# Graph attention and its FFN on one core: a seam without zeroing, a row list in two halves, a flag through TensorE and four output places

## The chip, the cores and the metric

One core of one Trainium2 chip runs the whole kernel. The time is device microseconds of one execution; several are run, and the median counts. The kernel before took 1850.45 us (three runs, 1841.69 to 1850.93).

## The reference, cut to what matters

`x` has 8192 rows of 256, `adj` is 8192 x 8192 with some nine entries above zero in a row (a diagonal always among them). H = 8 heads, G = 64 slices.

```python
# graph attention
h = (x @ W.T).reshape(n, H, D)
attn = s_src[:, None, :] + s_dst[None, :, :] + adj[:, :, None] * We[:, 0] + be
attn = softmax(leaky_relu(where(adj > 0, attn, -inf), 0.2), axis=1)
x1 = einsum('ijh,jhd->ihd', attn, h).reshape(n, H * D) + x @ Wr.T + br
# FFN: rows are shared out to slices, slices are mixed, and given back
...
weights = softmax((layernorm(x1) ...) / temperature)
...
out = x1 + slices_given_back @ out_w.T + out_b
```

## The kernel before, in words

Rows are worked in 64 tiles of 128 (`NT`). All engines run programs of their own in blocks; a block ends when all of them have ended. The order within an engine is written out by hand.

**First block** (from L346): normalised rows, their features (`node_table`) and residuals (`residual_rows`) go to memory. **Scan** (from L601): each tile's adjacency (4 MB, two places in `adj`) is folded by TensorE into few columns; VectorE takes out up to 17 entries a row (10 in own slots, others packed across rows), GpSimd gathers their rows of `node_table`, VectorE makes the softmax weights and scales the gathered rows, TensorE sums them (`add_up`, L668), VectorE adds them to the residual (`add`, L958), SP stores the tile in `x_rows`. The loop over `i` (L702 for TensorE, L966 for VectorE) works on tile `i` in its scan, on `i - 2` in its softmax and on `i - 3` in its sums. `bring_back` (L691) sends the packed entries' scores to their owners; VectorE waits for it in `soften` step 2 (L921). `compare` (L850), seven steps on all 64 tiles' lists, is run once, at `i == NT` (L1010).

**Second stage** (from L1140): layernorm of `x1`, slice logits, softmax and two products, over 66 places: 64 tiles, and two extra tiles (`EXC`) with the rows whose entries the scan could not list. What is extra is found by a list: 19 steps on VectorE (L1144 to L1165), two products for a prefix over partitions (L1433), eight indirect stores by GpSimd (L1457), a load of the row numbers, and a fetch of up to 128 whole adjacency rows, 4 MB (`fetch`, L1465). The extra work of tile `e` then lies in the places from `X_FIRST + 18 * e` on: 6 places of maxima, 6 of indices, a list, comparisons, eight places with three gathers each by GpSimd (L1489), a softmax at the 23rd (L1231), and sums. In a place VectorE does `shift(i)`, `weights(i - 1)`, a `look_ahead` (statistics of later tiles) and the extra part, ScalarE eight exponentials and three copies (L1379 to L1388), TensorE `logits(i + 2)`, `turn(i + 3)` and `sums(i - 1)`, GpSimd an addition into `slice_sum` (L1501), SP a store of the weights. `weights(i)` waits for `slice_sum` of three places before. A flag, whether the lists overflowed, is reduced over partitions by GpSimd (L1508) after place `X_FLAG`; it decides on a dense branch (L1540), which is not taken here.

Before these places GpSimd zeroes `big` and `xresid` (L1451, L1452), VectorE does the whole list and then the first eight tiles' statistics (`norm.first`, L1306); SP loads x in eight pieces of eight tiles, each issued when the one before has landed (L1514).

**Hydra stage** (from L1809): a small sequential network on 64 slices. **Output stage** (from L2040): for each of 66 tiles SP loads the weights (256 KB, four places `wt`), TensorE makes four products into one of two PSUM places `p_y` (L2060), VectorE adds x into one of two places of `ob` (L2074), ScalarE issues the store (L2105), and GpSimd adds the bias ahead (L2087) and stores the extra tiles by index at the end.

`Steps` (L86) lets an engine wait for each own step before the next.

## Time and profile before

| What | Value |
|---|---|
| Median of the runs shown | 1850.45 us (1841.69 to 1850.93) |
| The profiled execution's own time | 1847.81 us |
| Its span | 1846.0 us |
| Busy: PE, DVE, ACT, POOL | 1621.9, 1466.0, 1300.2, 1127.7 us |
| Scan block ends, second stage begins | 1271.2 us |
| Output stage's products begin | 1717.7 us |
| Output stage: product records (L2060) | 528, 119.0 us busy |

The span is the profiled part of the execution; what lies around it is 1.8 us. PE is TensorE, DVE VectorE, ACT ScalarE, POOL GpSimd, SP the queue engine; a q behind a name is the engine's sequencer. In the rows of the timeline stand start, duration, engine, line, operation, output and inputs, a count where like instructions were merged, and in brackets how long the engine had been idle and what ended that.

### The profile page before, as it was taken

To read this page: it belongs to the slowest core of one execution; us is meant where nothing else is said; L and a number is where in the kernel's file an instruction comes from. 1 tells how busy PE (TensorE), PEld (TensorE's weight loads), DVE (VectorE), ACT (ScalarE), POOL (GpSimd) and SP (SyncE) were. 2 spreads that over 40 slices of the span, in tenths; PEclk is the share of its full clock that TensorE was granted. 3 is DMA by queue.
4 is the path that set the end of the run, shared out by engine and by line. 5 is a ranking of instruction groups with operands and counts; after the bars stand their busy time and mean duration, and the time that the engine had idled before them with its cause. 6 is when DMAs were issued, how large, how long until landed. Compare 5 with 4: busy or idle time off the path is not lost. (4 is left out here: it accounts for less than half of the span.)

```text
span 1846.0 us, 24236 instructions
## 1 busy us (share of the span) xinstructions
PE 1621.9 (88%) x5826; PEld 1003.1 (54%) x5826; DVE 1466.0 (79%) x4233; ACT 1300.2 (70%) x1893; POOL 1127.7 (61%) x983
## 2 busy tenths in 40 slices
PE   7997799999999999999999999973888987966998
PEld 6784355555555555555555555552444543535777
DVE  5663799999999999999999999987698865436222
ACT  2335988898889888898889888830898776851000
POOL 2333777777788888887777777874338546320720
PEclk9998999999999999999999999986999998986899
DMA  7576989999899999999999999932335231140576
GB/s 185 189 249 241 354 332 346 352 342 339 335 359 347 342 341 348 352 349 337 342 351 347 336 335 353 350 105 84 133 119 186 69 100 45 46 172 1 155 208 178
DMA packets 150168, 463.91 MB, mean 251 GB/s; under 512 B 33546, under 2 KB 103455, under 8 KB 141605
## 3 DMA queue, kind: packets, MB, share of 16 engines
q1 hardware_dynamic: 105808, 369.47, 52.8%
q0 software_dynamic: 33792, 83.86, 15.1%
q10 hardware_dynamic: 10448, 9.26, 1.5%
q8 instruction: 42, 0.69, 0.2%
q14 instruction: 78, 0.63, 0.1%
HBM read 428.97 MB, written 51.65 MB: 260 GB/s over the span
## 5 line engine op out<-in xcount | busy, mean ns | idle before, releaser
L765 POOL DMA_INDIRECT near<-node_table,column x576 | 733.1, 1273 | 212.7 <-issue 160.2
L736 ACT ACTIVATE seen<-adj 128x5120 bf16<-128x5120 f32 (+1 forms) x128 | 462.0, 3609 | 2.0
L731 ACT ACTIVATE seen<-adj 128x8192 bf16<-128x8192 f32 x64 | 450.0, 7031 | 16.4 <-PEq L346 10.3
L658 PE MATMUL p_f<-adj,fold_diag 128*128 128x512 f32 x768 | 390.7, 617 | 12.4 <-PEq L346 10.1
L658 PE MATMUL p_f<-half,fold_diag 128*128 128x512 f32 x640 | 299.9, 600 | 0.0
L678 PE MATMUL p_o<-near,ident 128*128 128x256 f32 x1280 | 293.9, 386 | 3.1 <-DVE near L580 3.1
L678 PEld LDWEIGHTS p_o<-near,ident 128*128 128x128 f32 x1280 | 247.9, 194 | 64.4 <-issue 32.2
L1352 ACT ACTIVATE ex<-logit,top 128x64 f32<-128x64 f32 x528 | 175.7, 338 | 16.7 <-DVE top L1289 16.5
L580 DVE TENSOR_TENSOR near<-near,w 128x1280 f32<-128x1280 f32 x128 | 185.1, 1488 | 2.2
L658 PEld LDWEIGHTS p_f<-half,fold_diag 128*128 128x128 f32 x640 | 117.5, 191 | 125.0 <-issue 125.0
L1501 POOL TENSOR_TENSOR slice_sum<-slice_sum,sw 128x512 f32<-128x512 f32 x65 | 82.8, 1273 | 163.0 <-DVE sw L1301 155.5
L813 DVE SCALAR_TENSOR_TENSOR half<-adj 128x2560 f32<-128x2560 f32 x64 | 181.2, 2830 | 0.0
L1406 PE MATMUL p_l<-wct,b_xn_t 128*128 128x512 f32 x264 | 136.4, 643 | 44.3 <-DVE top L1289 23.0
L658 PEld LDWEIGHTS p_f<-adj,fold_diag 128*128 128x128 f32 x768 | 130.8, 193 | 71.9 <-issue 64.8
L1418 PE MATMUL p<-sw,b_xn 128*128 128x512 f32 x264 | 126.3, 601 | 0.0
L2060 PE MATMUL p_y<-z_out,big 128*128 128x256 f32 x528 | 119.0, 383 | 6.5 <-DVE ob L2074 4.8
L742 ACT ACTIVATE w<-z 128x136 f32<-128x136 f32 x64 | 20.2, 316 | 141.3 <-DVE z L933 141.3
L2060 PEld LDWEIGHTS p_y<-z_out,big 128*128 128x128 f32 x528 | 98.2, 190 | 27.6 <-DVE ob L2074 11.5
L1406 PEld LDWEIGHTS p_l<-wct,b_xn_t 128*128 128x128 f32 x264 | 51.2, 202 | 112.0 <-issue 69.4
L537 POOL TENSOR_TENSOR x_sb<-x_sb,br 128x256 f32 x64 | 46.6, 727 | 100.3 <-DVE xn L267 100.2
L796 DVE MAX8 leaders<-p_f 128x8 f32<-128x256 f32 x256 | 90.6, 416 | 15.6 <-PE p_f L658 15.6
L2074 DVE TENSOR_TENSOR ob<-x,p_y 128x256 f32<-128x256 f32 x64 | 26.4, 420 | 94.7 <-DMA out<-ob 56.3
(323 smaller groups left out, 2598.9 us busy)
## 6 DMA issues: line engine op xcount, KB each, us to landing
adj<-in_adj SPq DMA_DIRECT2D x64, 4096.0 KB
slice_weights_t<-sw_t SPq DMA_DIRECT2D x66, 256.0 KB, 2.0
big<-slice_weights_t SPq DMA_DIRECT2D x66, 256.0 KB, 3.1
near<-node_table,column POOLq DMA_INDIRECT x576
node_table<-row_out SPq DMA_DIRECT2D x64, 132.0 KB, 3.4
resid<-residual_rows SPq DMA_DIRECT2D x64, 132.0 KB, 3.2
near<-node_table SPq DMA_DIRECT2D x64, 132.0 KB, 14.4
x_rows<-resid SPq DMA_DIRECT2D x64, 128.0 KB, 2.6
```

The lines of the kernel that those rows point to most:

```text
L580: return eng.tensor_tensor(rows, rows, weight.unsqueeze(3).broadcast_to([P, n, H, D]), ALU.mult)
L658: mm = pe.matmul(p_f[u][:, side * SPAN:(side + 1) * SPAN], fold_diag[:, g * P:(g + 1) * P], src[:, block * SPAN:(block + 1) * SPAN], start ...
L678: mm = pe.matmul(p_o[u][:], by, near[:, n + k, 0:C], start=k == 0, stop=k == SLOTS - 1)
L731: nc.scalar.activation(seen[:], adj[:, u, :], ACT.Sign, accum_out=count[:, tile:tile + 1]).then_inc(counted, 1)
L736: nc.scalar.activation(seen[:, at], adj[:, tile % 2, at], ACT.Abs, accum_out=totals[:, part, tile:tile + 1]).then_inc(counted, 1)
L765: pool.indirect_dma_start(out=near[:, tile % NEARS * SLOTS + k, :], out_offset=None, in_=node_table, in_offset=bass.IndirectOffsetOnAxis(a ...
L796: ins = v.max(leaders[:, 0, 8 * c:8 * c + 8], p_f[u][:, c * QW:(c + 1) * QW])
L813: ins = v.scalar_tensor_tensor(half[:, u, :], adj[:, u, 0:width], 2.0 ** (16 * APART), adj[:, u, far:far + width], ALU.mult, ALU.max)
L1352: ins = nc.scalar.activation(ex[:, u, at], logit[:, u, at], ACT.Exp, bias=top[:, u, NEG_MAX, h:h + 1], scale=-1.0, accum_out=top[:, u, SUM ...
L1406: mm = pe.matmul(p_l[tile % 2][:], xn_t[:, tile % 4, b * P:(b + 1) * P], wct[:, b, :], start=b == 0, stop=b == 1)
L1418: mm = pe.matmul(p_1[b][:], xn[:, tile % 8, b * P:(b + 1) * P], sw[:, tile % 4, :], start=tile == 0, stop=tile == PLACES - 1)
L2060: mm = pe.matmul(p_y[u % 2][:], wt[:, u, q * P:(q + 1) * P], z_out[:, q, :], start=q == 0, stop=q == 3)
```

## The change

The diff does six things. (1) `adj` lives on past the scan, and `big` is its memory; GpSimd's two memsets go, and `xresid` and `b_xn_t` move into the rest of that memory. Lanes for which no row is fetched then hold old adjacency rows. (2) At the scan's end SP loads the first four tiles of `x_rows` into `x_early` while the last tiles are still worked; the second stage's statistics and ScalarE's normalising take them from there. (3) `compare` moves to `i == NT + 2`, ahead of the last `add`. TensorE's `bring_back` moves behind one more fold, and in the last two turns to the front, ahead of `add_up`. (4) The list is cut in two: its first 14 steps come behind the first three look-aheads, the other 5 (`end_list`) behind `shift(0)`; TensorE's prefix products move behind two `logits`. `X_FIRST` is 7, not 5, which moves all extra work, the flag and the load of the hydra weights (`loads_big`) two places later. (5) The flag: VectorE makes it 0 or 1, TensorE sums it over partitions with `ones` at place `X_FLAG + 2`, VectorE reads it from PSUM. (6) `ob` has four places, and the output loops run four tiles a turn.

```diff
-X_FIRST = 5
+X_FIRST = 7
...
+                if self.early is not None and q == 0 and j < TQ // 2:
+                    rows = self.early[:, j, :]
+                else:
+                    rows = flat(self.x[:, ds(q * TQ + j, 1), 0:C])
+                nc.vector.bn_stats(stat6[:, j, :], rows).then_inc(self.collected, 1)
...
+        adj = sb("adj", [P, 2, N])
+        x_early = sb("x_early", [P, TQ // 2, C])
+        x2_half_in = sem("x2_half_in")
         scan = ctx.enter_context(ExitStack())
-        adj = sb("adj", [P, 2, N], c=scan)
...
+                            if i == NT:
+                                for r in range(TQ // 2):
+                                    sp.wait_ge(x_stored[r], 16)
+                                sp.dma_start(x_early[:], x_rows.rearrange("(t p) c -> p t c", p=P)[:, 0:TQ // 2, :]).then_inc(x2_half_in, 16)
...
                             folds = i + 1 < NT
+                            if NT <= i < NT + 2:
+                                bring_back(i - 2)
                             if i >= 3:
                                 add_up(i - 3)
...
                                 fold(i + 1, range(2, 4))
-                            if 0 <= i - 2 < NT:
-                                bring_back(i - 2)
                             if folds:
                                 fold(i + 1, range(4, 5))
+                            if 0 <= i - 2 and i < NT:
+                                bring_back(i - 2)
                             if i < NT:
                                 send_columns(i)
...
+                            if i == NT + 2:
+                                compare()
                             if i >= 3:
                                 add(i - 3)
...
-                            if i == NT:
-                                compare()
...
-        big = sb("big", [P, N + KX * ROW])
+        big = flat(adj[:])
+        aside = big[:, N + KX * ROW:2 * N]
...
                             v.tensor_reduce(over_flag[:], over[:], AX.X, ALU.max).then_inc(flag_max, 1)
+                            dve.wait_ge(flag_max, 1)
+                            v.tensor_scalar(over_flag[:], over_flag[:], 0.0, None, ALU.is_gt).then_inc(flag_max, 1)
                         if i == X_FLAG + 4:
                             dve.wait_ge(flag_all, 1)
-                            v.tensor_scalar(over_int[:], over_flag[:], 0.0, None, ALU.is_gt).then_inc(flag_done, 1)
+                            v.tensor_scalar(over_int[:], p_n[:, 0:1], 0.0, None, ALU.is_gt).then_inc(flag_done, 1)
...
-                    dve.wait_ge(x2_in, 16)
-                    norm.first(dve)
+                    dve.wait_ge(x2_half_in, 16)
+                    for j in range(TQ // 2 + 1):
+                        if j == TQ // 4:
+                            dve.wait_ge(x2_in, 16)
+                        norm.turn(dve, 0, j)
                     norm.invert(dve, 0)
...
                     for i in range(EARLY):
                         look_ahead(i)
+                    bad_step = step = Steps(dve, bad)
+                    step(v.memset(over[:], 0.0))
...
+                    step(v.tensor_scalar(keep[:, 0:NT], exc[:], -1.0, 1.0, ALU.mult, ALU.add))
+                    def end_list():
+                        assert bad_step.n == BAD
+                        dve.wait_ge(prefixed, 1)
+                        bad_step(v.tensor_copy(prefix[:], p_n[:]))
...
                     for i in range(PLACES):
                         shift(i)
+                        if i == 0:
+                            end_list()
...
+                        rows = x_early[:, tile, :] if tile < TQ // 2 else x_sb[:, tile, :]
...
-                    pe.wait_ge(bad, 9)
-                    pe.matmul(p_n[:, 0:1], before[:], excs[:], start=True, stop=True)
-                    pe.matmul(p_n[:, 1:2], ones[:], excs[:], start=True, stop=True).then_inc(prefixed, 1)
                     for j in range(3):
                         turn(j)
                     for j in range(2):
                         logits(j)
+                    pe.wait_ge(bad, 9)
+                    pe.matmul(p_n[:, 0:1], before[:], excs[:], start=True, stop=True)
+                    pe.matmul(p_n[:, 1:2], ones[:], excs[:], start=True, stop=True).then_inc(prefixed, 1)
...
+                        if i == X_FLAG + 2:
+                            pe.wait_ge(flag_max, 2)
+                            pe.matmul(p_n[:, 0:1], ones[:], over_flag[:], start=True, stop=True).then_inc(flag_all, 1)
...
-                    nc.gpsimd.memset(big[:], 0.0)
-                    nc.gpsimd.memset(xresid[:], 0.0).then_inc(cleared, 1)
-                    pool.wait_ge(cleared, 1)
                     pool.wait_ge(emptied, 16)
                     pool.wait_ge(bad, BAD + 3)
...
-                        if i == X_FLAG + 1:
-                            pool.wait_ge(flag_max, 1)
-                            nc.gpsimd.partition_all_reduce(over_flag[:], over_flag[:], P, bass.bass_isa.ReduceOp.max).then_inc(flag_all, 1)
...
-            ob = sb("ob", [P, 2, C], c=c6)
+            ob = sb("ob", [P, 4, C], c=c6)
...
-                    def pair(i):
-                        for u in range(2):
-                            tile = i * 2 + u
+                    def four(i):
+                        for u in range(4):
+                            tile = i * 4 + u
                             wait(dve, y_stored[u], i * 16)
                             dve.wait_ge(y_done, tile + 1)
                             dve.wait_ge(biased, tile + 1)
-                            nc.vector.tensor_tensor(ob[:, u, :], flat(x_sb[:, ds(tile, 1), :]), p_y[u][:],
+                            nc.vector.tensor_tensor(ob[:, u, :], flat(x_sb[:, ds(tile, 1), :]), p_y[u % 2][:],
                                                     ALU.add).then_inc(y_added, 1)
```

## Rows read from the trace of the kernel before

**Rows 1.** The chain that ended last, shares of the span by line.

```profile
by line: DMA out<-ob 3.5%; PE p_y L2060 2.0%; DVE ob L2074 0.6%; issue 0.4%; POOL out L2092 0.1%; ACTq L2105 0.1%; DVEq L2074 0.1%; DVEq L2072 0.1%; DVEq L2073 0.0%; DVE ob_x L2080 0.0%; POOLq L2091 0.0%; POOLq L2092 0.0%
```

**Rows 2.** Busy time by engine in the scan (window, length, us busy, instruction counts).

```profile
180.00:1230.00 1050.00, 971.14 (x3273) 567.82 (x3272) 1010.49 (x3076) 927.57 (x440) 825.40 (x693) 1.00 0.90 339
```

**Rows 3.** Timeline of one scan tile in steady state, around bring_back.

```profile
714.82 0.43 PE L693 MATMUL p_spare<-spare_dst,owner 128*128 128x56 f32 x2 [0.87 <-DVE spare_dst L917]
...
715.09 1.08 PE L658 MATMUL p_f<-adj,fold_diag 128*128 128x512 f32 x2
...
715.89 0.20 DVE L923 TENSOR_TENSOR z<-score,p_spare 128x56 f32<-128x56 f32 x1
```

**Rows 4.** Timeline of the scan's end.

```profile
1246.05 6.12 PE L678 MATMUL p_o<-near,ident 128*128 128x256 f32 x20 [1.19 <-DVE near L580]
...
1247.63 0.22 DVE L856 TENSOR_TENSOR total<-totals 128x64 f32<-128x64 f32 x1
...
1254.19 1.15 DVE L862 TENSOR_REDUCE twins<-half 128x64 f32<-128x960 f32 x1
...
1260.64 7.35 PE L678 MATMUL p_o<-near,ident 128*128 128x256 f32 x20 [0.94 <-DVE near L580]
...
1268.46 0.42 DVE L961 TENSOR_TENSOR resid<-resid,p_o 128x256 f32<-128x256 f32 x1 [6.15 <-PE p_o L678]
```

**Rows 5.** Timeline of the seam and of the second stage's first places.

```profile
1271.20 12.21 POOL L1451 MEMSET big<- 128x14528 f32 x1 [8.20 <-POOLq L601]
...
1271.20 5.66 SPq L1516 DMA_DIRECT2D x<-x_rows  x2
...
1273.96 9.47 DVE L1156 TENSOR_SCALAR row_id<-listed,row_no 128x8 uint32<-128x8 f32 x1
...
1285.37 1.40 DVE L209 BATCH_NORM_STATS2 stat<-x 128x6 f32<-128x256 f32 x4 [0.17 <-DVE over L1165]
1285.75 1.06 POOL L1457 DMA_INDIRECT exc_rows<-row_id,spot  x1 [1.84 <-DVE over L1165]
...
1290.08 2.08 ACT L1338 ACTIVATE b_xn<-x,less,rstd 128x256 f32<-128x256 f32 x4 [0.78 <-DVE rstd L237]
...
1297.53 0.69 DVE L1288 TENSOR_TENSOR logit<-p_l,bc 128x512 f32<-128x512 f32 x1 [5.19 <-PE p_l L1406]
...
1299.66 0.66 DVE L1288 TENSOR_TENSOR logit<-p_l,bc 128x512 f32<-128x512 f32 x1
...
1300.06 1.06 POOL L1467 DMA_INDIRECT big<-in_adj,rows_of  x1 [2.20 <-DMA rows_of<-exc_rows]
...
1322.22 1.75 DVE L1177 MAX8 vals<-big 128x8 f32<-128x744 f32 x2
```

**Rows 6.** DMA issues by line (count, KB each, median us from issue to landing).

```profile
big<-slice_weights_t SPq DMA_DIRECT2D x66, 256.0 KB, 3.1
...
out<-ob ACTq DMA_DIRECT2D x64, 128.0 KB, 3.0
...
big<-in_adj,rows_of POOLq DMA_INDIRECT x2, 15.6
```

**Rows 7.** Timeline of GpSimd around the all-reduce, and VectorE's wait behind it.

```profile
1509.94 1.00 POOL L1480 DMA_INDIRECT big<-node_table,xcolumn  x1 [0.30 <-issue]
1516.63 0.51 POOL L1508 PARTITION_ALL_REDUCE over_flag<-over_flag  x1 [5.69 <-issue]
1524.14 1.25 POOL L1501 TENSOR_TENSOR slice_sum<-slice_sum,sw 128x512 f32<-128x512 f32 x1 [7.00 <-issue]
...
1546.78 0.36 DVE L1231 TENSOR_TENSOR xz<-big,xs 128x192 f32<-128x192 f32 x1 [8.95 <-DMA big<-node_table,xcolumn]
```

**Rows 8.** Timeline of TensorE in the output stage, like instructions merged.

```profile
1717.73 12.64 PE L2060 MATMUL p_y<-z_out,big 128*128 128x256 f32 x56 [1.45 <-PEq L1809]
...
1765.55 17.67 PE L2060 MATMUL p_y<-z_out,big 128*128 128x256 f32 x80 [0.76 <-DVE ob L2074]
...
1838.03 3.69 PE L2060 MATMUL p_y<-z_out,big 128*128 128x256 f32 x16 [0.45 <-DVE ob L2074]
```

More of the change, by code:

```diff
@@ L195, in build, with __init__ @@
         class Norm:
-            def __init__(self, name, x, negated=False):
-                self.x, self.negated = x, negated
+            def __init__(self, name, x, negated=False, early=None):
+                self.x, self.negated, self.early = x, negated, early
                 self.gate, self.collected, self.aggregated = pace, sem(f"{name}_collected"), sem(f"{name}_aggregated")
@@ L1059, in build @@
             xn = sb("b_xn", [P, 8, C], c=c4)
-            xn_t = sb("b_xn_t", [P, 4, C], c=c4)
+            xn_t = aside[:, 0:4 * C].rearrange("p (u c) -> p u c", u=4)
             logit = sb("logit", [P, 2, S], c=c4)
@@ L1072, in build @@
             p_1 = [ps(f"p_1{b}", [P, S], c4) for b in range(2)]
-            norm = Norm("second", x_sb, True)
+            norm = Norm("second", x_sb, True, x_early)
             x2_in = sem("x2_in")
@@ L1317, in _ @@
                         look_ahead(i)
+                    bad_step = step = Steps(dve, bad)
+                    step(v.memset(over[:], 0.0))
+                    step(v.tensor_tensor(exc[:], listed[:], count[:], ALU.not_equal))
+                    step(v.tensor_tensor(off[:], total[:], found[:], ALU.subtract))
+                    step(v.scalar_tensor_tensor(off[:], off[:], -1.0, off[:], ALU.mult, ALU.max))
+                    step(v.scalar_tensor_tensor(exc[:], off[:], TOLERANCE, exc[:], ALU.is_gt, ALU.max))
+                    step(v.scalar_tensor_tensor(exc[:], twins[:], 0.0, exc[:], ALU.is_gt, ALU.max))
+                    step(v.scalar_tensor_tensor(off[:], ends[:], float(P), spares[:], ALU.is_gt, ALU.mult))
+                    step(v.scalar_tensor_tensor(exc[:], off[:], 0.0, exc[:], ALU.is_gt, ALU.max))
+                    step(v.tensor_reduce(excs[:], exc[:], AX.X, ALU.add))
+                    step(v.tensor_tensor(off[:], exc[:], tile_no[:], ALU.mult))
+                    step(v.max(listed8[:], off[:]))
+                    step(v.tensor_scalar(row_id[:], listed8[:], float(P), row_no[:], ALU.mult, ALU.add))
+                    step(v.tensor_scalar(spot_f[:], listed8[:], 0.0, float(EXC * P), ALU.is_equal, ALU.mult))
+                    step(v.tensor_scalar(keep[:, 0:NT], exc[:], -1.0, 1.0, ALU.mult, ALU.add))
[3 more added lines that the diff above has]
+                        bad_step(v.tensor_copy(prefix[:], p_n[:]))
+                        bad_step(v.tensor_tensor(spot_f[:], spot_f[:], slot_no[:], ALU.add))
+                        bad_step(v.tensor_scalar(spot[:], spot_f[:], prefix[:, 0:1], None, ALU.add))
+                        bad_step(v.tensor_scalar(over[:, 0:1], excs[:], float(PER_P), None, ALU.is_gt))
+                        bad_step(v.tensor_scalar(over[:, 1:2], prefix[:, 1:2], float(EXC * P), None, ALU.is_gt))
                     for i in range(PLACES):
                         shift(i)
+                        if i == 0:
+                            end_list()
                         if i > 0:
@@ L1337, in normalise @@
                             act.wait_ge(xnegated, tile - NT + 1)
-                        nc.scalar.activation(xn[:, i % 8, :], x_sb[:, tile, :], ACT.Identity, bias=less[:, tile:tile + 1],
+                        rows = x_early[:, tile, :] if tile < TQ // 2 else x_sb[:, tile, :]
+                        nc.scalar.activation(xn[:, i % 8, :], rows, ACT.Identity, bias=less[:, tile:tile + 1],
                                              scale=rstd[:, tile:tile + 1]).then_inc(xn_done, 1)
@@ L2038, in build @@
             y_done, y_added = sem("y_done"), sem("y_added")
-            y_stored = [sem(f"y_stored{u}") for u in range(2)]
+            y_stored = [sem(f"y_stored{u}") for u in range(4)]
             with nc.Block() as block:
@@ L2073, in pair @@
                             dve.wait_ge(biased, tile + 1)
-                            nc.vector.tensor_tensor(ob[:, u, :], flat(x_sb[:, ds(tile, 1), :]), p_y[u][:],
+                            nc.vector.tensor_tensor(ob[:, u, :], flat(x_sb[:, ds(tile, 1), :]), p_y[u % 2][:],
                                                     ALU.add).then_inc(y_added, 1)
-                    loop(dve, NT // 2, pair)
+                    loop(dve, NT // 4, four)
                     for e in range(EXC):
@@ L2087, in _ @@
                         nc.gpsimd.tensor_tensor(xt, xt, out_b[:], ALU.add).then_inc(biased, 1)
-                    for u in range(2):
-                        pool.wait_ge(y_stored[u], 16 * (NT // 2))
+                    for u in range(4):
+                        pool.wait_ge(y_stored[u], 16 * (NT // 4))
                     for e in range(EXC):
@@ L2098, in _, with four @@
                 def _(act):
-                    def pair(i):
-                        for u in range(2):
-                            tile = i * 2 + u
+                    def four(i):
+                        for u in range(4):
+                            tile = i * 4 + u
                             rows = tile * P
@@ L2105, in pair @@
                             act.dma_start(t["out"][ds(rows, P), :], ob[:, u, :]).then_inc(y_stored[u], 16)
-                    loop(act, NT // 2, pair)
-                    for u in range(2):
-                        act.wait_ge(y_stored[u], 16 * (NT // 2))
+                    loop(act, NT // 4, four)
+                    for u in range(4):
+                        act.wait_ge(y_stored[u], 16 * (NT // 4))
 def pick(inputs):
```

27 lines of the change are left out of this document (2 added, 25 removed).

## The prediction

> **What bounds it now.** I read the chain that ended last first: in the output stage it is storing, not the products, 3.5% of the span in DMA out of ob against 2.0% in PE [rows 1]. Then the stages: in the scan of the adjacency (180 to 1230 us) DVE is busy 1010 of 1050 us and PE 971 [rows 2], so an edit there pays or costs only through DVE, and any cost comes 62 times over. Then the timeline of four places. In a scan tile [rows 3] PE stands idle 0.87 us until DVE has written spare_dst, and DVE takes the product up 1.07 us after PE began it. At the scan's end [rows 4] DVE spends 1247.63 to 1255.34 in compare with the last tile behind it, and later waits 6.15 us for PE. At the seam [rows 5] POOL zeroes big for 12.21 us from T = 1271.20; one small DVE step, row_id, starts at 1273.96 and ends at 1283.43, with the zeroing (1283.41), and statistics, normalising and products stand behind it. In the second stage [rows 7] POOL does nothing for 5.69 us ahead of the 0.51 us all-reduce and for 7.00 us behind it, while half of the second extra tile's gathers wait in its queue; DVE then idles 8.95 us for the last of them. In the output stage [rows 8] bursts of 16 matmul records (two tiles, eight a tile) alternate with unbroken stretches of 80.
>
> **Scan.** The only edit that repeats: in steady state PE folds one more block before bring_back. A fold is two records, 1.08 us; PE was idle there for 0.87, so bring_back starts at most some 0.2 us later. It takes 0.43, and DVE wants it 1.07 after its present start: 0.4 us are left [rows 3]. I take 0. The ends: a gain is excluded, as DVE is the bound and had no wait here; the loss, with a fold wholly behind spare_dst, is 1.08 + 0.43 - 1.07, about 0.45, or 0.6 with the hand-overs, a tile. This has the price of a rival below.
>
> **Scan's end.** compare goes into DVE's wait for the last sums. Naively 6.15 us of its 7.7 vanish. But in the last two turns bring_back now stands ahead of add_up in PE's queue. So add_up(62), begun at 1246.05, must wait for spare_dst of tile 63, which DVE without compare gives at about 1247.9; with bring_back it starts near 1248.4 and needs 6.1 to 7.4 us, and 0.5 more to DVE's add (1267.99 to 1268.46 in the next tile) [rows 4]: 1255 to 1256.3. DVE's add(62) stands ahead of the last tile's weights and scaling, so PE's products of tile 63, which began at 1260.64, begin near 1258.3; compare starts about 1.6 us behind them, as it did behind those of 1246.05, and its 7.7 us end near 1267.7, later than the last sums. The last add is some 0.6 us earlier, not 6; ends -0.7 to 2. The early half load adds one DMA to SP at place 64, long after the rows it needs were stored; no DVE or PE work waits for it.
>
> **Seam.** Removed: both memsets, and so the blocked row_id. Moved: the list, 14 steps, from ahead of the statistics to behind three look-ahead turns; its other 5 behind the first shift. Added: four early tiles in place of x's first half. With T the block's start:
> - Statistics of four tiles run at once. The rest wait for piece 0; SP's next issue, which waits for it too, was through 5.66 us after T, so it lands near T+5.3. From first statistic to normalise was 1285.37 to 1290.08, 4.7 us [rows 5]; about 3.3 of it is left then. Normalise starts near T+9 instead of T+18.9.
> - Look-ahead waits for piece 1, which SP issues only after piece 0 has landed: about T+11. Three turns, six statistics (1.40 us for four), take about 2.4. The list's first 11 steps took until 1273.96, 2.7 us; 14 unblocked take 3.5: T+17.
> - The first logits came 7.45 us after normalise (1290.08 to 1297.53): T+16.4. So the list lies beside them and sticks out by 0.6.
> - shift(0) takes 1.4. The 5 steps of end_list wait for PE's prefix products, now behind two logits in PE's queue, about T+19; then 1.0 for the steps and 0.9 for a look-ahead: shift(1) at T+21 instead of T+28.5 (1299.66). ACT's exponentials, which pace the early places, wait only for shift(0): T+18.5 instead of T+27.8.
>
> 7.5 us by DVE, 9.3 by ACT; I take 8. Lower end 4.5 (fetch, below), upper 10.3 (normalise to normalise). A product of 0.6 us in PE's queue is nothing here, since PE waits for ACT.
>
> What is late next is the row fetch. POOL's eight puts begin when spot is ready, T+20.5 instead of T+14.5; from first put to fetch was 1285.75 to 1300.06, and the row lands 15.6 later [rows 5, 6]: T+50.5. Extra work began at place 5 at 1322.22, T+51. It now begins at place 7: T+51 less 8, and two plain places of up to 5.6 us (four lie between 1299.66 and 1322.22), T+51 to 54. It just fits; X_FIRST of 7 costs nothing itself, since extra work is moved, not added. slice_sum also starts after the fetch, near T+37, and weights(4), near T+43, is the first to need it. loads_big goes two places later, with five places still behind it.
>
> By the Trainium skill ("SBUF — State Buffer", section "Who interferes with whom") DVE's tensor_scalar can use the port pair shared with GpSimd, and whoever comes second blocks for the whole instruction. The trace agrees: 9.47 us for an 8-element step that ended with the memset [rows 5]. By that rule the puts, now beside DVE's places, could be held as well; the first rival has that price.
>
> **Flag.** Removed: the all-reduce. Between the last gather ahead of it (ended 1510.94) and slice_sum at 1524.14 lie 13.2 us [rows 7]. From POOL's return at 1524.14 to the landing of its last gather at 1546.78 passed 22.6; from 1510.94 that ends at 1533.6, and some 3 us later where the sums wait for weights: 1537. DVE got there at 1537.83. So the whole wait of 8.95 goes, and nothing takes its place. Added: one small DVE step and one product on PE, whose flag was set two places before, so that nothing queues behind the wait. I take 8.9, ends 5 (gathers land 4 late) and 9.8 (with what ACT could run ahead). The Trainium skill ("GPSIMD Engine Reference", section 2.1, "Instruction dispatch") gives about 6 us without an instruction for the first call of freshly loaded code; by it the two gaps are loads there and back, and both go.
>
> **Output.** Four places in ob: a store of 3.0 us [rows 6] is wanted back after four tiles, not two. Late next is PE. Unbroken it takes 17.67/10 = 1.767 us a tile; the stage took 1717.73 to 1841.72, 124.0 us for 66 [rows 8]. 66 x 1.767 = 116.6, a gain of 7.4 at most. DVE's 0.43 a tile and PE's two PSUM places don't bind: p_y of two tiles back has 1.77 us to be read. Weight loads land in 3.1 us [rows 6] with three tiles, 5.3 us, to do it. I take 6.7; lower end 3, if denser traffic slows loads.
>
> **Sum.** 0.6 + 8 + 8.9 + 6.7 = 24.2 off the profiled execution's 1847.8 (span 1846.0) is 1823.6. The median shown, 1850.45, is 2.6 above that execution; halfway between I say 1825. Ends of the terms: 11.8 to 29.5, that is 1818 to 1836.
>
> **Rivals.**
> 1. The fetched rows come late: DVE stalls at place 7. For: it fits only to the microsecond, and lanes without a listed row now keep old adjacency rows, so that their gathers move data. Against: puts here took 1.06. 5 us late for the first row and 3 in its gathers: 1833.
> 2. The output stays bound by transfers: stores and loads together grow from 384 KB in 1.88 us to 384 KB in 1.77; if loads pass 5.3 us, the gain is 1 us: 1831. Against: 3.1 us now.
> 3. The gathers bind without the all-reduce, as POOL's queue is full: 3 of 8.9 us are won: 1831. Against: the 1537 above.
> 4. Slower: PE's extra fold lies behind spare_dst, DVE waits 0.6 us in each of 62 tiles, 37 us, less 24: 1862. It decides from 0.4 us a tile. Against: PE's idle time in [rows 3] covers the fold but for 0.2.
> 5. It doesn't do what it says: without zeroing, old rows in unused lanes raise the flag and the dense branch runs, far above 2000 us. Against: eight edges of a row in one eleventh of it, or over 24 in all, are needed.
>
> **How the numbers follow.** Forecast 0.62; rival 1 0.14, 2 0.10, 3 0.08, 4 0.04, 5 0.02. The first three still end faster unless several meet. The range: 1818 less the 6 us by which the shown runs reach lower, 1812; the three rivals and the median's 2.6 on top, 1839. This kernel's measurement tells about 0.5%, 9 us, from no change: faster is below 1841, slower above 1860. Faster 0.89, same 0.06, slower 0.05.
>
> **What would show it.** The scan's period unchanged, no wait of DVE on bring_back in steady state. The last add within 2 us of where it was. row_id under 0.5 us; first normalise about 9 us after the seam, first exponentials about 18.5. No wait above 2 us for the fetched row at place 7. No gap in POOL near the flag, and DVE's wait for the second gathers below 2 us. In the output stage PE unbroken at 1.77 us a tile, with no wait of DVE for out. Wrong if any of these waits is back elsewhere in its stage, or if the second stage is not some 9 us shorter behind its first places.

## The result and the profile after

The changed kernel takes 1822.59 us (median of four runs, 1818.66 to 1827.14), against 1850.69 for the kernel before on the same chip: a ratio of 0.9854, 95% interval 0.9834 to 0.9875. The forecast was 1825, in a range of 1812 to 1839. The profiled execution took 1818.66 us with a span of 1816.9, 29.1 less than the span before. The two traces, stage by stage, each from its own marks:

| stretch | before | after | difference | forecast |
|---|---|---|---|---|
| scan, from the second tile's first write of half to the last tile's | 1030.80 | 1026.20 | -4.6 | 0 |
| scan's end, from there to the start of the last add | 57.60 | 55.41 | -2.2 | -0.6 |
| second stage, to ScalarE's copy of t1 | 382.62 | 372.38 | -10.2 | -16.9 |
| to the first product of the output stage | 66.65 | 64.19 | -2.5 | 0 |
| output stage, to the span's end | 128.27 | 118.60 | -9.7 | -6.7 |

So the total came out about as forecast, but not its parts. I read the chain by line first. It now is TensorE's products, where it had been stores [rows 1]:

```profile
PE p_y L2078 6%; DMA out<-ob 0%; POOL out L2110 0%; DVE ob L2092 0%; ACTq L2123 0%; DVEq L2092 0%; POOLq L2109 0%; POOLq L2107 0%; POOLq L2110 0%
```

**Output.** The timeline of TensorE in that stage is one row, where [rows 8] showed bursts; and among the waits of VectorE there the one for stores is gone (columns: us in total, times, longest; first the row of the kernel before, then those of the changed one):

```profile
1698.30 114.20 PE L2078 MATMUL p_y<-z_out,adj 128*128 128x256 f32 x528 [1.71 <-PEq L1827]
```

```profile
DVE ob L2074 <- DMA out<-ob: 56.3, 29, 3.4
```

```profile
DVE ob L2092 <- PE p_y L2078: 80.0, 60, 2.9
DVE ob L2092 <- POOL x L2105: 5.2, 4, 1.3
```

114.20 us for 66 tiles is 1.730 a tile. The 1.767 came from one unbroken stretch of before, and not the longest, which has 136 records and 1.76 a tile. In its middle the tiles start 1.73 us apart as well; its first tile and its last two take 1.80 or more, which does not break a merged row.

**Scan's end.** The timeline answers to [rows 4]: compare now begins 1.6 us behind the last tile's products, as forecast, and the last add stands right behind it with no wait.

```profile
1252.40 6.24 PE L688 MATMUL p_o<-near,ident 128*128 128x256 f32 x20 [1.19 <-DVE near L586]
...
1253.99 0.21 DVE L868 TENSOR_TENSOR total<-totals 128x64 f32<-128x64 f32 x1
...
1260.54 1.15 DVE L874 TENSOR_REDUCE twins<-half 128x64 f32<-128x960 f32 x1
...
1261.73 0.42 DVE L973 TENSOR_TENSOR resid<-resid,p_o 128x256 f32<-128x256 f32 x1
```

**Seam.** The second block starts at T = 1264.47. The timeline answers to [rows 5]; T+ stands for the distance from there.

```profile
1270.09 0.75 DVE L213 BATCH_NORM_STATS2 stat<-x 128x6 f32<-128x256 f32 x2 [3.92 <-DMA x<-x_rows]
...
1273.36 2.07 ACT L1359 ACTIVATE b_xn<-x_early,less,rstd 128x256 f32<-128x256 f32 x4 [0.78 <-DVE rstd L241]
...
1281.00 0.23 DVE L1325 TENSOR_SCALAR row_id<-listed,row_no 128x8 uint32<-128x8 f32 x1
...
1284.87 0.66 DVE L1280 TENSOR_TENSOR logit<-p_l,bc 128x512 f32<-128x512 f32 x1
...
1299.64 1.05 POOL L1488 DMA_INDIRECT adj<-in_adj,rows_of  x1 [2.20 <-DMA rows_of<-exc_rows]
...
1314.72 0.59 ACT L1381 COPY sw_t<-p_s 128x512 f32<-128x512 f32 x1 [6.86 <-DMA slice_weights_t<-sw_t]
...
1315.63 3.78 PE L1427 MATMUL p_l<-wct,adj 128*128 128x512 f32 x4 [6.31 <-ACT adj L1365]
...
1318.75 0.20 DVE L1288 RECIPROCAL top<-top 128x8 f32<-128x8 f32 x1 [7.53 <-ACT ex L1373]
...
1320.47 1.74 DVE L1167 MAX8 vals<-adj 128x8 f32<-128x744 f32 x2
```

Up to the fetch every step is within 1 us of where it was forecast: first piece T+5.6, normalise T+8.9, row_id 0.23 us instead of 9.47, second shift T+20.4, fetch T+35.2. VectorE does not wait for the fetched row: the MAX8 has no bracket. But ahead of it stands a wait that no part of the forecast has. ScalarE's copy of place 4's weights waits 6.86 us for the store of place 2, and TensorE and VectorE wait with it; VectorE meets it at the weights of place 6, the number that the expectation of the first experiment gives it. The view of the tile sw_t for 1296 to 1326 us says why: of five stores the median one lands 2.3 us after its issue, and one took 14.1, about as long as the 4 MB row fetch that was issued just ahead of it.

```profile
DMA to landing us min/median/max: 2.0/2.3/14.1
```

The view of stretches (PE busy, PEld, DVE, ACT, POOL, then the granted TensorE clock, DMA share, GB/s) shows what came on top: after these 6.31 us without work TensorE ran at half the granted clock, 1.2 of 2.4 GHz, and its four products took 3.78 us, where 1.88 is usual.

```profile
1308.00:1315.00 7.00, 1.32 (x4) 0.25 (x2) 3.15 (x8) 0.28 (x1) 1.82 (x2) 0.96 0.75 295
1315.00:1318.00 3.00, 2.37 (x3) 1.17 (x4) 0.00 (x0) 3.00 (x16) 0.00 (x0) 0.50 0.24 91
```

Counted from the last add of the scan, place 0 comes 9.1 us sooner than before, place 8 only 5.1, place 24 only 3.1, and place 46, just ahead of the flag's wait in the kernel before, only 1.4.

**Flag.** The timeline answers to [rows 7]: beside the flag GpSimd goes on from gather to gather, and the step that had waited 8.95 us for the last of them waits for nothing.

```profile
1511.87 1.00 POOL L1501 DMA_INDIRECT adj<-node_table,xcolumn  x1 [0.30 <-issue]
1511.89 0.28 PE L1470 MATMUL p_xn<-over_flag,ones 128*128 128x1 f32 x2
...
1514.39 1.26 POOL L1522 TENSOR_TENSOR slice_sum<-slice_sum,sw 128x512 f32<-128x512 f32 x1 [1.51 <-DVE sw L1293]
...
1539.28 0.83 DVE L1221 TENSOR_TENSOR xz<-adj,xs 128x192 f32<-128x192 f32 x1
```

**Scan.** Here the forecast was 0 and the trace shows 4.6 us. Compared period by period, 30 or so of the tiles take 16.53 us instead of 16.67, and the others 16.53 in both. [Rows 3] had shown one of the others.

### The profile page after: what moved, and what is told of

It is laid out like the page before. It is cut to its first block and busy times, and to the rows that moved or that the text cites. A ratio compares the mean times of both kernels' runs of the same rounds, so it can differ in the third digit from the quotient of the medians.

```text
span 1816.9 us, 24149 instructions
## 1 busy us (share of the span) xinstructions
PE 1627.6 (90%) x5828; PEld 1008.6 (56%) x5828; DVE 1463.0 (81%) x4234; ACT 1299.9 (72%) x1893; POOL 1135.1 (62%) x980
## 3 DMA queue, kind: packets, MB, share of 16 engines
q0 software_dynamic: 33792, 83.89, 15.5%
## 5 line engine op out<-in xcount | busy, mean ns | idle before, releaser
L777 POOL DMA_INDIRECT near<-node_table,column x576 | 750.3, 1303 | 187.8 <-issue 174.3
L668 PE MATMUL p_f<-adj,fold_diag 128*128 128x512 f32 x768 | 379.1, 614 | 10.3 <-PEq L352 9.6
L668 PEld LDWEIGHTS p_f<-adj,fold_diag 128*128 128x128 f32 x768 | 136.1, 193 | 99.8 <-issue 94.3
L1427 PE MATMUL p_l<-wct,adj 128*128 128x512 f32 x264 | 132.9, 628 | 39.8 <-ACT adj L1365 23.2
L2078 PE MATMUL p_y<-z_out,adj 128*128 128x256 f32 x528 | 114.2, 379 | 1.7 <-PEq L1827 1.7
L2078 PEld LDWEIGHTS p_y<-z_out,adj 128*128 128x128 f32 x528 | 100.2, 190 | 16.0 <-issue 2.4
L1427 PEld LDWEIGHTS p_l<-wct,adj 128*128 128x128 f32 x264 | 49.6, 196 | 106.6 <-issue 63.4
L1373 ACT ACTIVATION_READ_ACCUMULATOR ex<-logit,top 128x1 f32 x528 | 101.2, 192 | 0.0
## 6 DMA issues: line engine op xcount, KB each, us to landing
near<-node_table SPq DMA_DIRECT2D x64, 132.0 KB, 14.3
```

The source lines that it names most:

```text
L668: mm = pe.matmul(p_f[u][:, side * SPAN:(side + 1) * SPAN], fold_diag[:, g * P:(g + 1) * P], src[:, block * SPAN:(block + 1) * SPAN], start ...
L777: pool.indirect_dma_start(out=near[:, tile % NEARS * SLOTS + k, :], out_offset=None, in_=node_table, in_offset=bass.IndirectOffsetOnAxis(a ...
L1373: ins = nc.scalar.activation(ex[:, u, at], logit[:, u, at], ACT.Exp, bias=top[:, u, NEG_MAX, h:h + 1], scale=-1.0, accum_out=top[:, u, SUM ...
L1427: mm = pe.matmul(p_l[tile % 2][:], xn_t[:, tile % 4, b * P:(b + 1) * P], wct[:, b, :], start=b == 0, stop=b == 1)
L2078: mm = pe.matmul(p_y[u % 2][:], wt[:, u, q * P:(q + 1) * P], z_out[:, q, :], start=q == 0, stop=q == 3)
```

## The experiments

Eleven kernels, each built from the changed one and timed against the kernel before. Stage times are from their traces; "the changed kernel" is the profiled execution above. Of the eleven and the changed kernel, those whose stage has the same code agree within 1.5 us in the scan and its end, within some 4 in the second stage, and within some 2 in the output stage; smaller differences are not told apart here. In the output stage the three longest of them (those with bring_back ahead of the fold, with the fill and with eight early tiles) took 3.5 us for the first tile, at a granted clock of 0.79 to 0.81 over the first 10 us, where the changed kernel took 1.80 at 1.00.

**Four places for the stored weights.**

```
-            sw_t = sb("sw_t", [P, 2, S], c=c4)
+            sw_t = sb("sw_t", [P, 4, S], c=c4)
-            swt_stored = [sem(f"swt_stored{u}") for u in range(2)]
+            swt_stored = [sem(f"swt_stored{u}") for u in range(4)]
-                        wait(act, swt_stored[u], (i // 2) * 16)
+                        wait(act, swt_stored[i % 4], (i // 4) * 16)
```

> The changed kernel with four places in sw_t instead of two (stores of the weights counted by four semaphores). Theory: what is missing of the seam's gain went into a store that lies behind the 4 MB row fetch (14.1 us to its landing, 2.0 for the median store), which holds ScalarE's next copy of weights for 6.86 us at place 6 and TensorE for 6.31; the same again, 5.4, behind the big loads. With four places both waits go: place 8 starts 6.5 to 8 us earlier against the block's start, the second stage is 9 to 13 us shorter (369.65 now), and the kernel takes 1808 to 1815. Rival A: the stall only moves work; the stage is bound by the later places and ends within 2 us of where it did. Rival B: the fetched row is what is late, so that VectorE then waits for it at place 7 for 3 to 6 us and less than 4 us is won there.

Measured: 1807.92 us, ratio 0.9778 (0.9759 to 0.9798). A store still takes 14.3 us to land, but the tile's view now has one wait for a store, 1.9 us, where there were three of 15.5 together (the changed kernel's row, then two of this one's):

```profile
  DMA slice_weights_t<-sw_t: 15.5, 3
```

```profile
  DMA slice_weights_t<-sw_t: 1.9, 1
...
DMA to landing us min/median/max: 2.0/2.0/14.3
```

Place 8 starts 4.9 us sooner, less than the 6.5 to 8 expected, and the second stage is 13.3 shorter (359.12), a little more than expected; 7.7 of it come behind the last place's shift, where the changed kernel waits 5.4 us for a store behind the big loads. The stretch behind the stage is 1.9 longer, so that 11.4 us reach the output stage. The theory stands; rival A falls, and so does B, for the MAX8 at place 7 (T+51.1) still waits for nothing, though by little: the row lands at T+50.7.

**bring_back ahead of the fold again.**

```
                             if folds:
                                 fold(i + 1, range(2, 4))
-                            if folds:
-                                fold(i + 1, range(4, 5))
                             if 0 <= i - 2 and i < NT:
                                 bring_back(i - 2)
+                            if folds:
+                                fold(i + 1, range(4, 5))
                             if i < NT:
                                 send_columns(i)
```

> The changed kernel with bring_back ahead of the fifth block's fold again in steady state (the scan's end stays as changed). Theory: the scan's 4.7 us came from this move alone, since send_columns no longer stands behind a fold in TensorE's queue and VectorE's take comes some 0.13 us a tile sooner in the tiles with merged blocks. Then the scan is 4 to 5.5 us longer, the period of such a tile is 16.67 us instead of 16.53, and TensorE's idle time ahead of bring_back is about 1.2 us again; all the rest within 1 us. Rival: the scan differs from run to run by a few us whatever the order; then the period stays at 16.53.

Measured: the scan takes 1031.73 us, 5.5 more, and 30 tiles have 16.67 again; 1826.65 in all, ratio 0.9879 (0.9857 to 0.9900). The order of these two lines is the cause. One such tile of this kernel, and then of the changed one:

```profile
298.08 0.21 DVE L929 TENSOR_TENSOR spare_dst<-mask,near 128x56 f32<-128x56 f32 x1
...
298.34 0.43 PE L703 MATMUL p_spare<-spare_dst,owner 128*128 128x56 f32 x2 [1.23 <-DVE spare_dst L929]
...
298.46 0.29 DVE L886 TENSOR_SCALAR past<-lane,ends 128x128 f32<-128x128 f32 x1
298.61 1.08 PE L668 MATMUL p_f<-adj,fold_diag 128*128 128x512 f32 x2
...
299.53 0.28 PE L699 MATMUL p_off<-payload,own 128*128 128x9 f32 x2
...
299.85 0.17 DVE L895 COPY take<-p_off 128x9 f32<-128x9 f32 x1
```

```profile
299.30 0.21 DVE L929 TENSOR_TENSOR spare_dst<-mask,near 128x56 f32<-128x56 f32 x1
...
299.56 0.43 PE L703 MATMUL p_spare<-spare_dst,owner 128*128 128x56 f32 x2 [0.39 <-DVE spare_dst L929]
...
300.49 0.39 PE L699 MATMUL p_off<-payload,own 128*128 128x9 f32 x2 [0.49 <-DVE payload L891]
...
300.96 0.16 DVE L895 COPY take<-p_off 128x9 f32<-128x9 f32 x1
```

The fold between them holds send_columns: it starts 1.45 us behind spare_dst, against 1.19, and VectorE's take comes 1.77 behind it, against 1.66. This 0.11 is a wait of VectorE that no view lists, as it is too short. With the fold moved ahead, TensorE is early for both. In the tiles of the kind that [rows 3] shows, send_columns of the kernel before came 1.45 us behind spare_dst as well, but VectorE came to its take later by itself, 1.78 behind in both kernels, as its step `past` takes 0.41 us there and not 0.29:

```profile
714.94 0.41 DVE L874 TENSOR_SCALAR past<-lane,ends 128x128 f32<-128x128 f32 x1
```

**The scan's last turns as before.**

```
-                            if i == NT + 2:
-                                compare()
                             if i >= 3:
                                 add(i - 3)
...
+                            if i == NT:
+                                compare()
```

(and bring_back in the last two turns behind add_up again)

> The changed kernel with the scan's last turns as before: bring_back behind the sums, and compare two turns earlier, ahead of the last tiles' sums. Theory: the time from the last tile's half to the last add is 1.5 to 2.5 us longer, not 6, as compare hides behind TensorE's sums in either order but for that; the rest within 1 us. Rival: the 2.0 us came with the scan's own shorter period and the end is the same, within 0.5 us.

Measured: 57.07 us from the last half to the last add, 1.7 more than the changed kernel, but only 0.9 more than the median of all eleven traces with the new order (56.2; 55.4 to 56.9). 1819.70 in all, ratio 0.9839 (0.9811 to 0.9867). Both traces with the old order (57.60 before) lie above all eleven with the new one, this one by 0.2. So it is a small gain, hardly above what like traces differ by, and certainly not 6; more cannot be said from one trace each.

**The fill back, the list where it is now.**

```
                 def _(pool):
+                    nc.gpsimd.memset(big[:, 0:N + KX * ROW], 0.0).then_inc(cleared, 1)
+                    pool.wait_ge(cleared, 1)
                     pool.wait_ge(emptied, 16)
```

> The changed kernel with the fill of the row and near-row buffers by GpSimd at the block's start again, but the list still behind the first statistics. Theory: the fill costs only through the list step that stands still while it runs, and through that as the list stood ahead of the statistics; here the fill (about 12 us) ends before the list begins at 13.8 us, so that the first normalise starts within 1 us of 8.9 us after the block's start, and the kernel takes 0 to 2 us more. Rival: other steps of VectorE (inverting, look-ahead) stand still for the fill too, and the first normalise starts 3 us or more later, at 12 us or after.

Measured: first normalise 16.00 us behind the last add, against 11.63; the second stage 6.1 longer; 1827.98, ratio 0.9885 (0.9863 to 0.9906). My theory falls and the rival stands. The timeline shows which steps stood still:

```profile
1265.69 12.21 POOL L1475 MEMSET adj<- 128x14528 f32 x1 [9.70 <-POOLq L607]
```

```profile
1265.84 1.40 DVE L213 BATCH_NORM_STATS2 stat<-x_early 128x6 f32<-128x256 f32 x4 [2.47 <-PEq L607]
...
1272.95 4.97 DVE L225 COPY mean<-moments 128x8 f32<-128x8 f32 x1
1273.03 4.91 DVE L226 TENSOR_SCALAR root_var<-moments 128x8 f32<-128x8 f32 x1
```

The statistics run at their usual 1.40 for four beside the fill; the first copy and the first tensor_scalar behind them, 0.17 us of work each, end with it at 1277.9. By the Trainium skill ("SBUF — State Buffer", section "Who interferes with whom") copy and tensor_scalar are among the steps that can take the port pair shared with GpSimd, and a step with at most one SBUF input outside such modes does not contend; the trace agrees on both, with 4.9 us for the one kind and 1.40 for the other. So [rows 5] named the step that happened to come first, not the only one. Moving the list alone would not have freed the seam.

**The list whole and first again.** Its 14 steps and the other five stand ahead of the first statistics, the prefix products first in TensorE's queue; no fill. (The run's name speaks of four places; this kernel has two.)

```
+                    bad_step = step = Steps(dve, bad)
+                    step(v.memset(over[:], 0.0))
...
                     dve.wait_ge(x2_half_in, 16)
                     for j in range(TQ // 2 + 1):
                         if j == TQ // 4:
+                            end_list()
                             dve.wait_ge(x2_in, 16)
```

> The changed kernel with the list whole and ahead of the first statistics again (its prefix products first in TensorE's queue), no fill, early rows as they are, and two places in sw_t. Theory: without a fill the list costs little there, since the statistics wait for the first piece until 5.5 us after the block's start anyway: first normalise at 8.5 to 10 us, second shift 1 to 3 us earlier than 20.3. The row fetch moves from 35 to about 20 us after the start and lands at 35, beside places 0 to 4, where the stores that lie behind it are fewer: ScalarE's wait for a store is 0 to 4 us instead of 6.9, and the kernel is 3 to 8 us faster than the changed one. Rival: the wait only moves with the fetch, 5 to 7 us at place 2 or 3, and the kernel is within 2 us of the changed one.

Measured: 1817.58 us, ratio 0.9823 (0.9799 to 0.9848). First normalise 12.09 us behind the last add, 0.5 later than the changed kernel, and the first shift in the same place. The wait for a store shrank to 3.3 us, since the fetch came sooner, though at T+27 and not T+20: GpSimd waited 7.8 us for its eight puts to land, where 1.8 is usual (7.9 in the other kernel with the list first), and why is open. So most of that wait was won, and place 24 came 3.8 us sooner; by place 28 that was given back, and the second stage is 1.8 longer than the changed one's. The medians differ by the 3 to 8 us expected, the traces do not bear it out, and it stays open. Cutting the list in two is worth next to nothing by itself: once the fill is gone, having it first makes the first normalise 0.5 us later and the second shift 1.1 sooner.

**No early rows.**

```
-                            norm = Norm("second", x_sb, True, x_early)
+                            norm = Norm("second", x_sb, True)
-                        if j == TQ // 4:
+                        if j == 0:
                             dve.wait_ge(x2_in, 16)
```

> The changed kernel whose second block does not read the early rows: all statistics wait for the first piece, as before (the early load is still issued). Theory: the early rows save the statistics of four tiles, 1.4 us, and a hand-over: first normalise 1.2 to 2 us later than the 8.75 us after the block's start, the kernel 0 to 2.5 us longer. Rival: the first piece lands later, as it shares its way with the early rows that land at the same time, and nothing is lost, within 0.5 us.

Measured: first normalise 1.4 us later (12.99 behind the last add), the second stage 1.5 longer, 1821.60 in all, ratio 0.9848 (0.9814 to 0.9882). As expected.

**The extra work from place 5 again.**

```
-X_FIRST = 7
+X_FIRST = 5
```

> The changed kernel with the extra work from place 5 again. Theory: the row lands about 50 us after the block's start whatever the place, and place 5 begins at 36: VectorE waits 9 to 13 us for the row there, but the store's wait of 6.9 lies beside this one and is no longer seen, so the second stage is 2 to 7 us longer than the changed one. Rival: the extra work starts sooner and its later steps find more room, so that the stage is no longer than before, within 1 us.

Measured: 1819.71 us, ratio 0.9841 (0.9813 to 0.9869); the second stage 370.70, 1.7 shorter than the changed one. In the trace VectorE's wait for the row and ScalarE's for the store end within 0.25 us of each other:

```profile
1314.28 1.77 DVE L1167 MAX8 vals<-adj 128x8 f32<-128x744 f32 x2 [7.65 <-DMA adj<-in_adj,rows_of]
1314.51 0.59 ACT L1381 COPY sw_t<-p_s 128x512 f32<-128x512 f32 x1 [5.28 <-DMA slice_weights_t<-sw_t]
```

They do lie beside each other, as the theory has it, but the wait for the row is shorter than the 9 to 13 us expected and nothing is lost on top, as the rival has it: the two places by which the extra work was put off brought nothing, because another transfer held the same stretch.

**The flag by the all-reduce again.**

```
+                        if i == X_FLAG + 1:
+                            pool.wait_ge(flag_max, 1)
+                            nc.gpsimd.partition_all_reduce(over_flag[:], over_flag[:], P, bass.bass_isa.ReduceOp.max).then_inc(flag_all, 1)
```

> The changed kernel with the flag gathered by GpSimd's all-reduce again. Theory: two gaps of 5 to 7 us are back in GpSimd beside it, the last gathers of the second extra tile are issued some 13 us later, VectorE waits 8 to 12 us for them and the second stage is 8 to 12 us longer. Rival: as rows are fetched earlier now and the second stage has other waits, the gathers have slack and less than 4 us is lost.

Measured: the second stage is 385.83 us, 13.4 longer, 11.6 of it behind place 48; 1833.83, ratio 0.9912 (0.9889 to 0.9935). The two gaps are back (GpSimd's rows), and so is the wait:

```profile
1519.49 0.38 POOL L1524 PARTITION_ALL_REDUCE over_flag<-over_flag  x1 [6.00 <-issue]
1527.08 1.26 POOL L1517 TENSOR_TENSOR slice_sum<-slice_sum,sw 128x512 f32<-128x512 f32 x1 [7.21 <-issue]
```

```profile
1549.46 0.36 DVE L1221 TENSOR_TENSOR xz<-adj,xs 128x192 f32<-128x192 f32 x1 [9.05 <-DMA adj<-node_table,xcolumn]
```

```profile
1553.66 3.75 PE L1425 MATMUL p_l<-wct,adj 128*128 128x512 f32 x4 [11.45 <-DVE top L1279]
```

```profile
1549.00:1558.00 9.00, 4.34 (x11) 2.19 (x12) 8.06 (x17) 3.12 (x17) 3.05 (x3) 0.53 0.01 2
```

The last two rows, of TensorE's timeline and of the view of stretches, have what my 8.9 left out: behind the wait TensorE, idle for 11.45 us, runs at a granted clock of 0.53, and its next four products take 3.75 us where 1.88 is usual. The wait of 9.05 and these 1.9 make 10.9 of the 11.6. The rest of the 13.4 lies ahead of place 48 and is within what these traces differ by.

**Two places in the output buffer again**, with its semaphores and the two loops by pairs.

```
-            ob = sb("ob", [P, 4, C], c=c6)
+            ob = sb("ob", [P, 2, C], c=c6)
...
-                    loop(dve, NT // 4, four)
+                    loop(dve, NT // 2, pair)
```

> The changed kernel with two places in the output buffer again. Theory: the whole gain of the output stage, 9.7 us (128.3 to 118.6 from TensorE's first product to the end), hangs on these places: VectorE waits for the store of two tiles back again, TensorE's run of 528 products breaks into bursts of 16 and of 80, and the stage is 8.5 to 10.5 us longer. Rival: a part of the gain comes with the denser loads of weights, as they are laid out now, and less than 6 us is lost.

Measured: the output stage takes 131.42 us, 12.8 more and above the 8.5 to 10.5 expected; 1835.61, ratio 0.9925 (0.9900 to 0.9951). VectorE's waits there name the store again:

```profile
DVE ob L2092 <- DMA out<-ob: 73.1, 31, 3.4
```

The gain hangs on these places. With two, the stage took 128.3 us before and 131.4 here, where more of it runs in bursts of 16 records; what breaks one stretch and not another is not shown.

**Four places and the list first; eight early tiles.** Two attempts at more on top of the first experiment. The first is the list-first kernel with four places in sw_t. The second has x_early of TQ tiles, so that no statistic waits for the first piece, the list behind invert and ahead of the look-ahead, and three places in sw_t:

```
-        x_early = sb("x_early", [P, TQ // 2, C])
+        x_early = sb("x_early", [P, TQ, C])
...
-                        if j == TQ // 4:
-                            dve.wait_ge(x2_in, 16)
                         norm.turn(dve, 0, j)
```

> Four places in sw_t and, besides, the list whole and ahead of the first statistics. Theory: once no store holds a place of sw_t, it does not matter where the row fetch lies, and the list's place is worth what it is worth to the first places: first normalise at 9.3 us after the block's start instead of 8.3, second shift at 19 instead of 20.7, together within 1.5 us of the kernel with four places alone (1807.9). Rival: an earlier row moves the extra work's first step, and 2 to 5 us are won.

> Early rows for all eight tiles of the first statistics, the list right behind them and ahead of the look-ahead, and three places in sw_t (no room for four beside the larger early buffer). Theory: nothing waits for the first piece: first normalise at 4.5 to 5.5 us after the block's start instead of 8.75, first shift at 12 to 13.5 instead of 17.1, row fetch about 5 us sooner; the store's wait of 6.9 shrinks to 0 to 3. The second stage is 8 to 14 us shorter than 369.5 and the kernel takes 1804 to 1812. Rival: the look-ahead then waits for the second piece at 11 us and holds the first shift behind it until 14 or later, so that under 2 us of the start is won.

Measured: 1807.76 us (ratio 0.9773, 0.9745 to 0.9801) and 1807.30 (0.9771, 0.9742 to 0.9801). In the second, normalise starts 7.58 us behind the last add, 4 sooner than in the changed kernel, and the first shift 3.1 sooner, at T+14, held back by the second piece as its rival has it in part; its second stage is 356.37, 16 shorter. The second stage of the first is 355.78. Against four places alone (1807.92) neither can be told apart: 3 us in the second stage are of the size by which traces of like stages differ. All three beat both kernels, the changed one by some 0.8%.

## Why the forecast came out

The sum of 24.2 met 29.1 in the profiled execution because a term that was forecast too large and four that were forecast too small made up for each other. That the total lands so near is in part luck. The last of the prediction's own signs speaks against it: the second stage was to be "some 9 us shorter behind its first places", and from the first shift to the copy of t1 it took 353.55 us before and 352.41 after, 1.1 less. Step by step:

- **Scan, "a gain is excluded, as DVE is the bound and had no wait here": failed.** 4.6 us came, 5.5 by the undoing. The step took one tile [rows 3] for all 62, and that tile is of the kind in which VectorE comes to take late by itself; in the other kind it waited 0.1 us a tile for send_columns, which stood behind a fold, and that is below what the views list as a wait. That bring_back itself would not be late, and so the fourth rival's refutation, held.
- **Scan's end, 0.6: right in mechanism.** compare ends last, as forecast; the size, 2.2 by the two traces, is 0.9 to 1.7 by undoing it, little above what like traces differ by.
- **Seam, 8: right up to the row fetch, then lost.** Place 0 came 9.1 us sooner, the normalise 10.0. But "what is late next is the row fetch" looked only at who needs the row. By VectorE's shifts the fetch was moved from beside places 1 to 4 to beside places 4 to 7; the stores of weights that were issued behind it landed with it, and sw_t had two places. The first rival had priced about this loss, 5 us and 3, but put it on VectorE and the gathers. Four places in sw_t gave back 13.3 us, of which 4.9 to 5.6 at this fetch; the remainder came behind the big loads, where the kernel before had waited 5.2 us for a store as well. With them 7.0 of the 9.1 us are still there at place 46, so that the step that failed is the path behind the fetch and not the start of the stage; where the other 2 went is open.
- **Within the seam, the fill: partly.** Its attribution to row_id alone was too narrow. Undone one by one, the fill is worth 4.4 us of the first normalise, the early rows 1.4, the list in two halves about 0.5. That is 6.3 of the 10.0; what the other 3.7 hang on, these runs, each undoing one, do not show.
- **Flag, 8.9 with ends 5 and 9.8: right in mechanism, too small.** The wait went whole and nothing took its place, but 11.6 us hang on it; the term left out what follows so long a wait at TensorE's lower clock. The kernel before shows it too:

```profile
1551.02 3.75 PE L1406 MATMUL p_l<-wct,b_xn_t 128*128 128x512 f32 x4 [11.10 <-DVE top L1289]
```

- **Output, 6.7, "a gain of 7.4 at most": right in mechanism, the bound wrong.** 9.7, since the cadence of 1.767 still held slow tiles at the stretch's ends; unbroken, 66 tiles take 1.730 each. Loads became slower to land (3.7 us, from 3.1 in [rows 6]) without binding, so the second rival did not come about.
- **Not in the forecast: 2.5 us between the second stage and the output stage.** It is 64.0 to 65.4 us in the eight traces in which ScalarE's last copy waits 2.4 us or more for TensorE's last sums, the changed kernel's among them, and 66.1 to 68.2 in the other five, that of before among them. That in the first kind the last store has landed by then, and the next block need not wait for it, is argued, not shown.

The all-reduce's two gaps, 5.69 and 7.00 in [rows 7], were 6.00 and 7.21 in the experiment. "GPSIMD Engine Reference", section 2.1, "Instruction dispatch", of the Trainium skill has about 6 us for freshly loaded code; the first gap agrees with it, and the second is about 1 us longer. Both go when the all-reduce does; that the second is a load of code as well, as the prediction has it, is not shown.

## What to carry to other kernels

Where a transfer of megabytes is moved, look at which other engine's stores are issued behind it and how many places their buffer has, not only at who reads what it brings. Where a stage has two kinds of tiles, read a tile of each before excluding a gain, and compare periods: waits of a tenth of a microsecond are in no list. A merged stretch of a timeline is no proof that an engine runs at its own pace throughout.

## What the runs showed of the hardware

A store of 256 KB that lands in 2.0 us took 14.1 behind an indirect fetch of 4 MB (14.9 us) issued from another engine, and 14.3 with four places. The Trainium skill ("DMA: Bandwidth & Descriptors", section "Issuing engines are not separate DMA queues") says that transfers run on the same 16 engines whoever started them, which this agrees with.

After TensorE had idled 6.31 us the granted clock was 0.50, 1.2 of 2.4 GHz; in the experiment with the all-reduce it was 0.53 in the 9 us around the end of 11.45 us without work. The next four products took 3.78 and 3.75 us instead of 1.88, which makes such a wait dearer than its length.

VectorE's product of weights, 0.75 us as a rule, took 1.78 where two of GpSimd's additions, one behind the other, ran beside it:

```profile
1302.78 5.78 POOL L1522 TENSOR_TENSOR slice_sum<-slice_sum,sw 128x512 f32<-128x512 f32 x4 [0.16 <-POOL slice_sum L1519]
...
1304.24 1.78 DVE L1293 SCALAR_TENSOR_TENSOR sw<-ex,keep,top 128x512 f32<-128x512 f32 x1
```
